# A CIN and top tower on one core: a 14th split tile, VectorE's rests in one block, rounded passes of two units ahead of a low pass

## The chip, the cores and the metric

One Trainium2 chip, one of its cores. The metric is the device time of one execution in microseconds, lower is better.

## The reference

For a batch of 1024, 32 embedding rows of 64 numbers are gathered by index from 32 tables. A compressed interaction network of two layers follows, and then a three-layer tower.

```python
e = stack([tbl_f[ids[:, f]] for f in range(32)])        # 1024 x 32 x 64
# layer 0: h = e.  layer 1: h = the first 64 rows of layer 0's output
z = einsum('bhd,bmd->bhmd', h, e)                       # every pair of fields
out = relu(einsum('bcd,oc->bod', z.reshape(...), W_i) + b_i)   # W0 128 x 1024, W1 128 x 2048
# the last 64 rows of layer 0 and all 128 of layer 1 are summed over d: 192 features
h = relu(concat([features, dense]) @ W_top1 + b_top1)   # 208 -> 512
h = relu(h @ W_top2 + b_top2); y = h @ W_top3           # 512 -> 256 -> 1
```

Everything is float32.

## The kernel before

**Tiling.** The batch is cut into 64 chunks of 16 samples, so a chunk has 16 x 64 = 1024 columns (`COLS`). Partitions hold pairs of fields. VectorE makes the products of a layer's input with shifted copies of the embeddings (`product`, L480, its instruction L512), a *unit* of two 128x1024 tiles at a time (`PAIR` = 2). Layer 1 has eight units, `("a", j)` and `("b", j)` for j = 0 to 3; kind a multiplies by `h_a`, kind b by `h_b`, both in PSUM. Layer 0 has two units, `("l0", 0)` and `("l0", 1)`, which multiply by `x4`, in SBUF, plus a small term of `squares`, which comes over DMA. The shifted copies of units with j below 2 are in `front` (double-buffered by the chunk's parity), the others in `back` (one buffer). TensorE multiplies the tiles by the weights (L620) and accumulates in `acc0` for layer 0 and `acc1` for layer 1.

**Whole and split tiles.** TensorE can take a tile *whole*, in float32, which shows in the profile as two matmul records for each half of 512 columns. Or the tile is *split*: ScalarE rounds it to fp32r (`high_part`, L715, the "high"), GpSimd or VectorE subtracts this from the tile (`low_part`, L330 and L544, the "low", which texts below call the rest), and TensorE runs three fp32r passes, high by `w_high`, high by `w_low` and low by `w_high`, one record for each half. `POOL_LOWS` and `DVE_LOWS` say which units are split, how many of their two tiles, and who makes the low: GpSimd for b0, b1, b2 and ("l0", 1), VectorE for a2, one tile of a3, and ("l0", 0). That makes 13 split tiles out of 20 in a chunk.

**Order.** Every engine runs a hand-written `step(c)` for chunks 1 to 63 (chunk 0 has its own code with half tiles, `FIRST`). In step c TensorE does layer 1 of chunk c and then layer 0 of chunk c+2 (`ahead(c)`). Between them stand semaphores that count units: `unit_made`, `high_made`, `pool_low_made`, `dve_low_made`, `unit_used`. Buffers are rings: four of `whole`, three of `cut` (units split in both tiles), three of `high` and `low`.

- VectorE: products b0, a0, b1, a1; `sums1` (L549), the reduction of layer 1's output of the chunk before; products b2, b3, a2, a3, ("l0", 0) of chunk c+2; low of a2; product ("l0", 1); low of a3; low of ("l0", 0).
- ScalarE: highs, in between `relu_out1` (L764, from `acc1` into the SBUF tile `relu1`), `square`, `sums0` (L752, sums of `acc0`'s features, four samples early and twelve at the end), `spread_b` (L733) and `spread_a` (L743), which write layer 0's relu of the next chunk into `h_b` and `h_a`.
- GpSimd: lows of b0, b1, b2, the row numbers (L300), `low_squares` (L338), four gathers (L318) for chunk c+3, and, once VectorE's low of ("l0", 0) is made, the low of ("l0", 1).
- SyncE's queue: load of `x4` (L398), of `front` in two parts after a0's and a1's products (L385), twelve moves of squares (L407), load of `back` after a3's product, four stores of gathered rows (L378).
- TensorE: `layer1` waits for `acc1_free` (the relu), then uses unit after unit, the high passes of a split unit directly followed by its low pass. `layer0` waits for `acc0_free` (the last of `sums0`).

After the steps come the tower's matmuls (L695).

## Time and profile before

| | |
|---|---|
| median of 3 runs | 2017.46 us (2017.29 to 2018.43) |
| profiled execution | 2018.02 us, of which the span from first to last instruction is 2016.2 us |
| TensorE matmul / weight load busy | 1997.4 us (99%) / 1311.2 us (65%) |
| VectorE / ScalarE / GpSimd busy | 1944.2 (96%) / 1615.0 (80%) / 1835.9 us (91%) |
| granted TensorE clock | 1.00 of full speed |

The matmul time is modelled for its ends, so consecutive matmuls overlap in the rows; the distance between two starts is the better measure of what one costs. The same holds for the other engines: a row's duration is some 0.1 us longer than its pitch. In the rows PE is TensorE, PEld its weight loads, DVE VectorE, ACT ScalarE, POOL GpSimd, SPq SyncE's queue.

### The profile page before, as it was taken

The numbers are of one execution on the slowest core, as the hardware profiler recorded it, in microseconds if no ns is written. First come the engines' busy times: TensorE is split into PE (matmuls) and PEld (weight loads), VectorE is DVE, ScalarE is ACT, GpSimd is POOL, SyncE is SP. The second block draws the span as 40 slices with busy tenths as digits, with TensorE's granted clock in tenths as the row PEclk, the third lists the DMA queues.
The fourth block names the chain that finished last, engine by engine and source line by source line (L and its number), as shares of the span: only waits on it lengthen the run. The fifth ranks groups of instructions, "written<-read, shape, count | busy, mean of one in ns | idle before, by whom it ended". The sixth has DMA issues, their size and how long they took to land.

```text
span 2016.2 us, 27061 instructions
## 1 busy us (share of the span) xinstructions
PE 1997.4 (99%) x6984; PEld 1311.2 (65%) x6984; DVE 1944.2 (96%) x912; ACT 1615.0 (80%) x3094; POOL 1835.9 (91%) x891
## 2 busy tenths in 40 slices
PE   7999999999999999999999999999999999999999
PEld 3566666666666666666666666666666666666664
DVE  5999999999999999999999999999999999999991
ACT  4878878878878878878878888788788788788772
POOL 3799999999999999999999999999999999999950
PEclk9999999999999999999999999999999999999999
DMA  7545555545555554554554555554555554555520
GB/s 224 204 172 190 185 171 180 195 171 178 191 176 173 191 181 170 187 188 166 185 194 166 180 199 167 173 205 167 171 199 175 171 199 174 173 190 184 173 106 0
DMA packets 106339, 355.09 MB, mean 176 GB/s; under 512 B 25938, under 2 KB 66802, under 8 KB 82131
## 3 DMA queue, kind: packets, MB, share of 16 engines
q1 hardware_dynamic: 96050, 343.34, 49.4%
q0 software_dynamic: 8192, 8.40, 1.8%
q10 hardware_dynamic: 2080, 3.17, 0.5%
q8 instruction: 7, 0.11, 0.0%
q14 instruction: 10, 0.07, 0.0%
HBM read 313.12 MB, written 16.78 MB: 164 GB/s over the span
## 4 chain that ended last, share of the span: by engine, by line
PE 94%; POOL 1%; ACT 1%; DMA 1%; issue 1%; SPq 1%; DVE 0%; ACTq 0%; POOLq 0%; DVEq 0%
PE acc L620 92%; POOL low L330 1%; PE acc L609 1%; PE h_a L695 1%; PE acc L695 1%; PE h_b L695 1%; POOL gath L318 1%; ACT acc L752 0%; ACT h_b L733 0%; DMA gath<-in_tables,rows_sb 0%; DMA front<-x_twice 0%; SPq L417 0%; ACT high L715 0%; DMA x<-x_twice 0%; DMA x_twice<-gath 0%
## 5 line engine op out<-in xcount | busy, mean ns | idle before, releaser
L330 POOL TENSOR_TENSOR low<-cut,high 128x1024 fp32r<-128x1024 f32 x504 | 1193.4, 2395 | 56.3 <-ACT high L715 45.4
L715 ACT ACTIVATE high<-cut 128x2048 fp32r<-128x2048 f32 x378 | 725.4, 1919 | 323.1 <-DVE cut L512 299.9
L620 PE MATMUL acc<-whole,w_sb 128*128 128x512 f32 x1764 | 797.6, 592 | 0.0
L318 POOL DMA_INDIRECT gath<-in_tables,rows_sb x256 | 593.3, 2318 | 70.6 <-issue 67.9
L620 PE MATMUL acc<-high,w_high 128*128 128x512 f32 x1512 | 552.6, 446 | 1.7 <-ACT relu L764 1.2
L620 PEld LDWEIGHTS acc<-whole,w_sb 128*128 128x128 f32 x1764 | 334.0, 189 | 321.1 <-issue 301.5
L620 PE MATMUL acc<-high,w_low 128*128 128x512 f32 x1512 | 468.7, 391 | 0.0
L620 PE MATMUL acc<-low,w_high 128*128 128x512 f32 x1512 | 405.5, 390 | 4.0 <-POOL low L330 4.0
L512 DVE TENSOR_TENSOR cut<-x,front 128x2048 f32<-128x2048 f32 x126 | 393.5, 3124 | 0.0
L620 PEld LDWEIGHTS acc<-high,w_high 128*128 128x128 f32 x1512 | 280.6, 189 | 151.2 <-issue 106.9
L620 PEld LDWEIGHTS acc<-low,w_high 128*128 128x128 f32 x1512 | 283.8, 188 | 65.5 <-POOL low L330 5.7
L620 PEld LDWEIGHTS acc<-high,w_low 128*128 128x128 f32 x1512 | 284.3, 188 | 62.7
L544 DVE TENSOR_TENSOR low<-cut,high 128x2048 fp32r<-128x2048 f32 x126 | 291.2, 2311 | 2.0 <-ACT high L715 2.0
L512 DVE TENSOR_TENSOR cut<-h_b,front 128x2048 f32<-128x2048 f32 x126 | 286.7, 2275 | 0.0
L752 ACT ACTIVATE acc<-acc,b_sb 64x64 f32<-64x64 f32 x1024 | 280.9, 275 | 7.2 <-PE acc L620 5.6
L512 DVE TENSOR_TENSOR whole<-h_a,front 128x2048 f32<-128x2048 f32 x126 | 286.5, 2274 | 0.0
L733 ACT ACTIVATE h_b<-acc,b_sb 32x1024 f32<-32x1024 f32 x252 | 270.3, 1073 | 3.9
L752 ACT ACTIVATION_READ_ACCUMULATOR acc<-acc,b_sb (+1 forms) x1024 | 210.4, 205 | 0.0
L512 DVE TENSOR_TENSOR cut<-h_a,back 128x2048 f32<-128x2048 f32 x63 | 143.2, 2273 | 0.0
L512 DVE TENSOR_TENSOR cut<-h_b,back 128x2048 f32<-128x2048 f32 x63 | 143.2, 2273 | 0.0
L512 DVE TENSOR_TENSOR whole<-h_b,back 128x2048 f32<-128x2048 f32 x63 | 143.2, 2273 | 0.0
L512 DVE TENSOR_TENSOR whole<-h_a,back 128x2048 f32<-128x2048 f32 x63 | 143.2, 2273 | 0.0
(62 smaller groups left out, 982.0 us busy)
## 6 DMA issues: line engine op xcount, KB each, us to landing
front<-x_twice SPq DMA_DIRECT2D x126, 1024.0 KB, 8.2
back<-x_twice SPq DMA_DIRECT2D x63, 2048.0 KB
x<-x_twice SPq DMA_DIRECT2D x63, 512.0 KB, 3.8
x_twice<-gath SPq DMA_DIRECT2D x256, 64.0 KB, 1.6
squares_parts<-squares_high SPq DMA_DIRECT2D x504, 32.0 KB
squares_parts<-squares_low SPq DMA_DIRECT2D x252, 32.0 KB
gath<-in_tables,rows_sb POOLq DMA_INDIRECT x256
back<-x_twice SPq DMA_DIRECT2D x8, 256.0 KB, 8.7
```

Source lines behind the costliest of these rows:

```text
L318: pool.indirect_dma_start(gath[p][:, j * DIM:(j + 1) * DIM], None, tables, bass.IndirectOffsetOnAxis(ap=rows_sb[p][:, j:j + 1], axis=0),). ...
L330: op = pool.tensor_tensor(l[:, e, :], made(c, unit)[:, e, :], h[:, e, :].bitcast(f32), ALU.subtract)
L512: dve.tensor_tensor(made(c, unit)[:, :, :], a, b, ALU.mult).then_inc(unit_made, 1)
L544: dve.tensor_tensor(l[:, 0:n, :], made(c, unit)[:, 0:n, :], h[:, 0:n, :].bitcast(f32), ALU.subtract).then_inc(dve_low_made, 1)
L609: last = pe.matmul(acc[:, half(h)], first_weights(unit, e), x[:, e, :], start=start and e == 0, stop=stop and e == PAIR - 1)
L620: last = pe.matmul(acc[:, cols], w, x[:, cols], start=start, stop=stop)
L695: last = pe.matmul(acc_top[n % TOPS][0:m, :], w, x, start=i == 0, stop=i == len(operands) - 1)
L715: act.activation(h[:, 0:n, :], made(c, unit)[:, 0:n, :], ACT.Copy).then_inc(high_made, 1)
L733: last = act.activation(h_b[g * FIELDS:(g + 1) * FIELDS, :], acc0[lo:lo + FIELDS, :], ACT.Relu, bias=b0_sb[lo:lo + FIELDS, 0:1])
L752: last = act.activation(cols, cols, ACT.Relu, bias=b0_sb[0:FEATS0, 0:1], accum_out=feats0[0:FEATS0, bass.ds(number(c) * CHUNK + b, 1)])
```

## The change

- ("a", 1) gets one split tile with VectorE's low: 14 split tiles, 6 whole ones. One-tile highs and lows get two buffers (`SINGLES`). Room comes from dropping `relu1`: `relu_out1` works in place in `acc1`, and `sums1` reads `acc1`. Layer 1 of the next chunk therefore waits for `summed1`, not for the relu.
- VectorE's order becomes b0, b1, `sums1`, b2, a0, a1, a2, a3, b3, ("l0", 0), ("l0", 1), and then its four lows in one block.
- For chunks from 3 on (`LIFTED`) ScalarE copies `x4` into `h_a` (`lift`), between a3's product and ("l0", 0)'s, and the layer-0 products read `h_a`. `spread_a` comes after both, at the end of ScalarE's step.
- `sums0` is done early, in two halves, ahead of the lift. Layer 0 waits for `h_a_ready` as well.
- TensorE takes high passes ahead of other units' low passes, with whole units between them.
- SyncE's `back` load waits for b3's product, now the last of layer 1's; its `front` loads wait for a0 and a1 as before, which now stand fourth and fifth. GpSimd's `low_squares` moves ahead of the low of b1.

```diff
-L1 = [("b", 0), ("a", 0), ("b", 1), ("a", 1), ("b", 2), ("b", 3), ("a", 2), ("a", 3)]
+L1 = [("b", 0), ("b", 1), ("b", 2), ("a", 0), ("a", 1), ("a", 2), ("a", 3), ("b", 3)]
+L1_USES = [("b", 0), ("a", 0), ("b", 1), ("b", 3), ("b", 2), ("a", 1), ("a", 2), ("a", 3)]
-DVE_LOWS = {("a", 2): 2, ("a", 3): 1, ("l0", 0): 2}
+DVE_LOWS = {("a", 1): 1, ("a", 2): 2, ("a", 3): 1, ("l0", 0): 2}
...
@@ gpsimd step
-                low_part(c, ("b", 1))
                 if exists(ahead(c)):
                     low_squares(ahead(c))
+                low_part(c, ("b", 1))
...
@@ sync step
-                    sp.wait_ge(unit_made, count(pairs, c, ("a", 3)))
+                    sp.wait_ge(unit_made, count(pairs, c, ("b", 3)))
                     load_back(after(c))
...
@@ vector
                 if unit == ("l0", 0):
-                    dve.wait_ge(x4_in, number(c) * 16)
+                    if is_lifted(c):
+                        dve.wait_ge(lifted, number(c) - (LIFTED - 1))
+                    else:
+                        dve.wait_ge(x4_in, number(c) * 16)
...
-                x = x4 if kind == "l0" else h_a if kind == "a" else h_b
+                x = h_b if kind == "b" else h_a if kind == "a" or is_lifted(c) else x4
...
             def sums1(c):
-                dve.wait_ge(acc1_free, number(c) + 1)
+                dve.wait_ge(relu1_made, number(c) + 1)
...
-                                  relu1[:, :].rearrange("p (b d) -> p b d", d=DIM),
+                                  acc1[:, :].rearrange("p (b d) -> p b d", d=DIM),
...
             def step(c):
                 product(c, ("b", 0))
-                product(c, ("a", 0))
                 product(c, ("b", 1))
-                product(c, ("a", 1))
                 sums1(before(c))
                 product(c, ("b", 2))
-                product(c, ("b", 3))
+                product(c, ("a", 0))
+                product(c, ("a", 1))
                 product(c, ("a", 2))
                 product(c, ("a", 3))
+                product(c, ("b", 3))
                 if exists(ahead(c)):
                     product(ahead(c), ("l0", 0))
+                    product(ahead(c), ("l0", 1))
+                low_part(c, ("a", 1))
                 low_part(c, ("a", 2))
-                if exists(ahead(c)):
-                    product(ahead(c), ("l0", 1))
                 low_part(c, ("a", 3))
                 if exists(ahead(c)):
                     low_part(ahead(c), ("l0", 0))
...
@@ tensor
             def layer0(c):
                 pe.wait_ge(acc0_free, number(c))
+                if not is_one(c):
+                    pe.wait_ge(h_a_ready, number(c) - 1)
...
             def layer1(c):
-                pe.wait_ge(acc1_free, number(c))
-                for unit in L1:
-                    use(c, unit, acc1, start=unit == L1[0], stop=unit == L1[-1])
+                pe.wait_ge(summed1, number(c))
+                high_use(c, ("b", 0), acc1, start=True)
+                high_use(c, ("b", 1), acc1)
+                low_use(c, ("b", 0), acc1)
+                whole_use(c, ("a", 0))
+                high_use(c, ("b", 2), acc1)
+                low_use(c, ("b", 1), acc1)
+                high_use(c, ("a", 1), acc1)
+                whole_use(c, ("b", 3))
+                low_use(c, ("b", 2), acc1)
+                low_use(c, ("a", 1), acc1)
+                high_use(c, ("a", 2), acc1)
+                high_use(c, ("a", 3), acc1)
+                low_use(c, ("a", 2), acc1)
+                low_use(c, ("a", 3), acc1, stop=True)
...
@@ scalar
+            def lift(c):
+                act.wait_ge(x4_in, number(c) * 16)
+                act.wait_ge(unit_made, count(pairs, c, ("a", 3), back=2))
+                act.activation(h_a[:, :], x4[:, :], ACT.Copy).then_inc(lifted, 1)
...
             def spread_a(c):
                 if is_one(c):
                     act.wait_ge(first_made, first(1, ("a", 3)))
+                elif exists(after(c)):
+                    act.wait_ge(unit_made, count(pairs, after(c), ("l0", 1)))
...
-                act.activation(relu1[:, :], acc1[:, :], ACT.Relu, bias=b1_sb[:, 0:1]).then_inc(acc1_free, 1)
+                act.activation(acc1[:, :], acc1[:, :], ACT.Relu, bias=b1_sb[:, 0:1]).then_inc(relu1_made, 1)
...
             def step(c):
+                relu_out1(before(c))
                 high_part(c, ("b", 0))
-                relu_out1(before(c))
                 high_part(c, ("b", 1))
                 if exists(ahead(c)):
                     square(ahead(c))
                 high_part(c, ("b", 2))
                 if exists(after(c)):
-                    sums0(after(c), 0, SUMS_EARLY)
+                    sums0(after(c), 0, CHUNK // 2)
+                high_part(c, ("a", 1))
+                if exists(after(c)):
+                    sums0(after(c), CHUNK // 2, CHUNK)
                 high_part(c, ("a", 2))
+                if exists(ahead(c)):
+                    lift(ahead(c))
+                high_part(c, ("a", 3))
                 if exists(after(c)):
                     spread_b(after(c))
-                high_part(c, ("a", 3))
                 if exists(ahead(c)):
                     high_part(ahead(c), ("l0", 0))
+                    high_part(ahead(c), ("l0", 1))
                 if exists(after(c)):
                     spread_a(after(c))
-                if exists(ahead(c)):
-                    high_part(ahead(c), ("l0", 1))
-                if exists(after(c)):
-                    sums0(after(c), SUMS_EARLY, CHUNK)
```

## Rows read from the trace of the kernel before

**Rows 1.** Windows, one step: PE, PEld, DVE, ACT, POOL busy; clock; DMA share, GB/s

```profile
1011.11:1041.50 30.39, 30.39 (x110) 20.27 (x109) 30.39 (x15) 25.18 (x49) 29.31 (x15) 1.00 0.51 181
```

**Rows 2.** Timeline of VectorE: start, duration, instruction; some rows of a step

```profile
1011.11 2.28 DVE L512 TENSOR_TENSOR cut<-h_b,front 128x2048 f32<-128x2048 f32 x1
...
1019.90 1.20 DVE L549 TENSOR_REDUCE feats<-relu 128x1024 f32 x1
...
1029.82 4.02 DVE L512 TENSOR_TENSOR cut<-x,front 128x2048 f32<-128x2048 f32 x1
...
1038.16 1.21 DVE L544 TENSOR_TENSOR low_one<-whole,high_one 128x1024 fp32r<-128x1024 f32 x1
1039.30 2.28 DVE L544 TENSOR_TENSOR low<-cut,high 128x2048 fp32r<-128x2048 f32 x1
1041.50 2.28 DVE L512 TENSOR_TENSOR cut<-h_b,front 128x2048 f32<-128x2048 f32 x1
```

**Rows 3.** Timeline of GpSimd over a step, the same instructions merged

```profile
1026.98 4.71 POOL L330 TENSOR_TENSOR low<-cut,high 128x1024 fp32r<-128x1024 f32 x2
1031.84 2.83 POOL L318 DMA_INDIRECT gath<-in_tables,rows_sb  x1 [0.16 <-issue]
...
1042.41 9.48 POOL L330 TENSOR_TENSOR low<-cut,high 128x1024 fp32r<-128x1024 f32 x4
...
1062.25 2.83 POOL L318 DMA_INDIRECT gath<-in_tables,rows_sb  x1 [0.16 <-issue]
```

**Rows 4.** Timeline near 99 us: a gather beside a VectorE product

```profile
97.85 2.27 DVE L512 TENSOR_TENSOR cut<-h_b,front 128x2048 f32<-128x2048 f32 x1
...
99.05 0.94 POOL L318 DMA_INDIRECT gath<-in_tables,rows_sb  x1 [0.30 <-issue]
```

**Rows 5.** Timeline of TensorE: layer 1 starts at 1020.50, layer 0 at 1044.81

```profile
1020.50 0.62 PE L620 MATMUL acc<-high,w_high 128*128 128x512 f32 x2
...
1023.22 3.60 PE L620 MATMUL acc<-whole,w_sb 128*128 128x512 f32 x8
...
1027.11 0.62 PE L620 MATMUL acc<-high,w_low 128*128 128x512 f32 x2
...
1044.81 0.72 PE L620 MATMUL acc<-high,w_high 128*128 128x512 f32 x2
```

**Rows 6.** Timeline of all engines at the start of a layer 0

```profile
1014.06 0.22 ACT L752 ACTIVATION_READ_ACCUMULATOR acc<-acc,b_sb  x1
...
1014.41 0.19 PEld L620 LDWEIGHTS acc<-high,w_high 128*128 128x128 f32 x1 [0.28 <-issue]
```

**Rows 7.** Timeline of TensorE: the start of chunk 1's layer 1

```profile
74.36 0.62 PE L620 MATMUL acc<-high,w_high 128*128 128x512 f32 x2
```

**Rows 8.** The chain that ended last: around chunk 63's layer 1

```profile
1957.10 1.12 ACT relu L764
...
1958.27 24.60 PE acc L620 x82
1982.87 3.44 PE h_a L695 x8
```

**Rows 9.** Timeline of ScalarE: some rows of a step

```profile
1029.68 4.33 ACT L733 ACTIVATE h_b<-acc,b_sb 32x1024 f32<-32x1024 f32 x4
1034.03 1.06 ACT L715 ACTIVATE high_one<-whole 128x1024 fp32r<-128x1024 f32 x1
...
1041.06 0.28 ACT L752 ACTIVATE acc<-acc,b_sb 64x64 f32<-64x64 f32 x1
...
1044.54 1.95 ACT L715 ACTIVATE high<-cut 128x2048 fp32r<-128x2048 f32 x1
```

**Rows 10.** Timeline of SyncE's queue in the same step

```profile
1048.32 2.75 SPq L385 DMA_DIRECT2D front<-x_twice  x2
1057.53 5.04 SPq L407 DMA_DIRECT2D squares_parts<-squares_high  x8
```

**Rows 11.** The tile front's loads from 100 to 1900 us

```profile
DMA to landing us min/median/max: 5.5/8.2/9.7
```

More of the change, by code:

```diff
@@ L36 @@
 FIRST = [(h, ("l0", j)) for h in range(HALVES0) for j in range(2)]
-FIRST += [(h, u) for h in range(HALVES0) for u in L1[:4]]
+FIRST += [(h, (k, j)) for h in range(HALVES0) for j in (0, 1) for k in "ba"]
 FIRST_FRONT = len(FIRST)
-FIRST += [(h, u) for h in range(HALVES0) for u in L1[4:]]
+FIRST += [(h, (k, j)) for h in range(HALVES0) for k in "ba" for j in (2, 3)]
 FIRST_SLOTS = 6
@@ L81, in dlrm_tower @@
         low = [sb(f"low{r}", [128, PAIR, COLS], f32r) for r in range(PARTS)]
-        high_one = sb("high_one", [128, 1, COLS], f32r)
-        low_one = sb("low_one", [128, 1, COLS], f32r)
-        relu1 = sb("relu1", [OUTS, COLS])
+        high_one = [sb(f"high_one{r}", [128, 1, COLS], f32r) for r in range(SINGLES)]
+        low_one = [sb(f"low_one{r}", [128, 1, COLS], f32r) for r in range(SINGLES)]
         squares = cut[RING_CUT - 1][0:FIELDS, 1, :]
@@ L162, in dlrm_tower @@
         h_b_ready = sem("h_b_ready")
+        lifted = sem("lifted")
         top_ready = sem("top_ready")
@@ L192, in dlrm_tower @@
         for k in range(1, CHUNKS):
-            order += [(k, u) for u in L1]
+            order += [(k, u) for u in L1_USES]
             order += [(k + 2, u) for u in L0] if k + 2 < CHUNKS else []
-        pairs = [x for x in order if x[1] != "squares"]
+        pairs = [(n, u) for n in (1, 2) for u in L0 if u != "squares"]
+        for k in range(1, CHUNKS):
+            pairs += [(k, u) for u in L1]
+            pairs += [(k + 2, u) for u in L0 if u != "squares"] if k + 2 < CHUNKS else []
         whole_units = [x for x in pairs if SPLIT.get(x[1]) != PAIR]
@@ L198, in dlrm_tower @@
         single_units = [x for x in pairs if SPLIT.get(x[1]) == 1]
-        split_units = [x for x in pairs if x[1] in SPLIT]
-        dve_lows = [x for x in pairs if x[1] in DVE_LOWS]
+        high_order = [u for u in L1 if u in SPLIT]
+        split_units = [x for x in pairs if x[0] in (1, 2) and x[1][0] == "l0"]
+        for k in range(1, CHUNKS):
+            split_units += [(k, u) for u in high_order]
+            split_units += [x for x in pairs if x[0] == k + 2 and x[1][0] == "l0"]
+        dve_lows = [(n, ("l0", 0)) for n in (1, 2)]
+        for k in range(1, CHUNKS):
+            dve_lows += [(k, ("a", 1)), (k, ("a", 2)), (k, ("a", 3))]
+            dve_lows += [(k + 2, ("l0", 0))] if k + 2 < CHUNKS else []
         pool_lows = [x for x in pairs if x[1] in POOL_LOWS]
@@ L213, in place, with is_lifted @@
             return at % n, (k - units[at - n][0], units[at - n][1]) if at >= n else None
+        def is_lifted(c):
+            return not isinstance(c[0], int) or number(c) >= LIFTED
         def first(h, unit):
@@ L240, in parts @@
                 return high[r], low[r], last
-            _, last = place(single_units, 1, c, unit)
-            return high_one, low_one, last
+            r, last = place(single_units, SINGLES, c, unit)
+            return high_one[r], low_one[r], last
         def cut_weights(unit):
@@ L604, in first_use @@
                 acc = acc0 if kind == "l0" else acc1
-                start, stop = unit in (L0[0], L1[0]), unit in (L0[-1], L1[-1])
+                start, stop = unit in (L0[0], FIRST[2 * HALVES0][1]), unit in (L0[-1], FIRST[-1][1])
                 x = first_slot(h, unit)
@@ L614, in first_squares @@
                 pe.wait_ge(first_squares_in, 16 * GROUPS)
-                pe.matmul(acc0[:, half(h)], w0_sq_sb[:, :], squares[:, half(h)], start=False, stop=False)
+                pe.matmul(acc0[:, half(h)], w0_sq_sb, squares[:, half(h)], start=False, stop=False)
             def banks(acc, w, x, start=False, stop=False):
@@ L621, in banks, with whole_use, high_use @@
                 return last
-            def use(c, unit, acc, start=False, stop=False):
-                n = SPLIT.get(unit, 0)
-                if not n:
-                    pe.wait_ge(unit_made, count(pairs, c, unit))
-                    for e in range(PAIR):
-                        last = banks(acc, w1_sb[:, WHOLE.index((unit, e)), :], made(c, unit)[:, e, :],
-                                     start and e == 0, stop and e == PAIR - 1)
-                    last.then_inc(unit_used, 1)
-                    return
-                high_p, low_p, _ = parts(c, unit)
+            def whole_use(c, unit):
+                pe.wait_ge(unit_made, count(pairs, c, unit))
+                for e in range(PAIR):
+                    last = banks(acc1, w1_sb[:, WHOLE.index((unit, e)), :], made(c, unit)[:, e, :])
+                last.then_inc(unit_used, 1)
+            def high_use(c, unit, acc, start=False):
+                n = SPLIT[unit]
+                high_p, _, _ = parts(c, unit)
                 pe.wait_ge(high_made, count(split_units, c, unit))
@@ L760, in relu_out1 @@
                 else:
-                    act.wait_ge(unit_used, count(order, c, L1[-1]))
-                if not is_zero(c):
-                    act.wait_ge(summed1, number(c))
-                act.activation(relu1[:, :], acc1[:, :], ACT.Relu, bias=b1_sb[:, 0:1]).then_inc(acc1_free, 1)
+                    act.wait_ge(unit_used, count(order, c, L1_USES[-1]))
+                act.activation(acc1[:, :], acc1[:, :], ACT.Relu, bias=b1_sb[:, 0:1]).then_inc(relu1_made, 1)
             act.wait_ge(w0_in, 48)
-            act.activation(w0_sq_parts[0:FIELDS, :], w0_sq_sb[:, :], ACT.Copy)
-            act.activation(w0_sq_parts[2 * FIELDS:, :], w0_sq_sb[:, :], ACT.Copy).then_inc(w_high_ready, 1)
+            act.activation(w0_sq_parts[0:FIELDS, :], w0_sq_sb, ACT.Copy)
+            act.activation(w0_sq_parts[2 * FIELDS:, :], w0_sq_sb, ACT.Copy).then_inc(w_high_ready, 1)
             act.wait_ge(w0_ready, 1)
```

23 lines of the change are left out of this document (14 added, 9 removed).

## The prediction

> **What bounds the kernel now.** I read the busy times of one step first: TensorE and VectorE are busy for all of its 30.39 us, GpSimd for 29.31 and ScalarE for 25.18 [rows 1]. Three full engines do not say which one sets the pace, so I then laid their timelines of a step side by side. Below, S is the moment at which VectorE starts the step's first product, ("b", 0).
>
> VectorE [rows 2]: S goes from 1011.11 to 1041.50, a step of 30.39, with no gap in it. A 128x2048 product or rest takes 2.20 from start to start (1039.30 to 1041.50; four products 8.79), a one-tile rest 1.14, and the reduce 1.13 (9.92 up to the layer-0 product, less four products). The odd row is the first layer-0 product, 4.02 long, whose operands both lie in SBUF. GpSimd's rests were running until 1031.69 [rows 3]; from there the product needed the usual 2.15. So it stood still while GpSimd read SBUF.
>
> GpSimd [rows 3]: the four gathers take 10.57 (1031.84 to 1042.41), though one alone takes 0.94 while VectorE multiplies out of PSUM [rows 4]; beside VectorE's SBUF-only work each ends about 0.94 after a boundary between VectorE's instructions. Then eight rests, the row numbers and the small squares_low take 19.7 (1042.41 to 1062.09, the 0.16 idle before the next gather taken off). The two engines thus hold a loop: VectorE's SBUF-only block from 1031.69 to 1041.50 (9.81), one gather's end (0.91), GpSimd's rests (19.7), and the product is free again: 30.4.
>
> TensorE [rows 5]: twelve fp32r matmuls take 2.72, 0.227 each; eight f32 and two fp32r take 3.89, so an f32 one is 0.429. Layer 1 has 28 and 54: 12.01 + 12.28 = 24.29, against 24.31 seen. Layer 0's 26 take the other 6.08 of the step; at 0.23 they make 5.98. The missing 0.1 is the wait for acc0: TensorE's load at 1014.41 comes 0.13 after ScalarE's last sum is read [rows 6]. TensorE's own need is 30.27, only 0.12 under the loop.
>
> **The change, part by part.**
>
> *One more split tile.* ("a", 1) tile 0 turns 4 f32 matmuls into 6 fp32r: -1.716 + 1.365 = -0.35. Layer 1 becomes 24 x 0.429 + 60 x 0.2275 = 23.94, the step 29.92. The other order of passes loads as many weights as matmuls and adds none.
>
> *VectorE.* Ten products, all with PSUM as one source (8 as now, 2 because x is lifted into h_a): 21.98; rests 2 x 1.14 + 2 x 2.20 = 6.68; reduce 1.13: 29.79, now under TensorE by 0.13. The lifted products I price as h_a's, 2.20. The reduce now reads PSUM; no row shows that. Its bounds are no extra, as a rest out of SBUF and a product out of PSUM both last 2.28 [rows 2], and 0.08, the distance between a row's duration and its pitch; I take none. The Trainium skill, "VectorE: DVE Perf Modes", section "The TRN2 errata", gives VectorE a fixed term of 120 cycles from PSUM against 58 from SBUF. By that, the two products and the reduce would cost 0.19 more, VectorE would stand at 29.98 and the whole about 4 us above my sum; the equal rows speak against it.
>
> *GpSimd.* Its rests begin at S, as now, since ("l0", 1) still waits for VectorE's last rest. They end at S+19.8. VectorE's SBUF-only block now starts behind ten products and the reduce, at S+23.1, so no rest of GpSimd meets it (2.4 each if one did), two or three gathers run at 1.24 apiece, and the last ends by S+27.5. The loop above is gone; GpSimd waits some 2 us per step.
>
> *ScalarE.* New: a lift of 128x1024 and a second one-tile round. The round's row is 1.06 [rows 9]; the lift is bounded by that and by the 1.12 of the 128x1024 relu [rows 8], and I take 1.1. 25.18 + 2.1 is 27.3 of 29.9. It is hidden if its order fits. Let TensorE start layer 0 of the next chunk p after S. ScalarE's relu starts at S+p; b0, b1, squares, b2, sixteen sums, a1, a2 and the lift follow, with one wait, at b2, for layer 0's last use at S+p+6.0. From there it is b2 1.9, sums 16 x 0.29 (twelve from 1041.06 to 1044.54), a1 1.0, a2 1.9 and the lift: S+p+16.5. VectorE wants it at S+18.72, so p may be up to 2.2. The relu must be in for the reduce at S+4.4: p up to 3.1. From below: TensorE's rest pass of ("a", 1) comes 23.6 after its layer-0 start and needs VectorE's rest at S+24.3: p at least 0.7; GpSimd's ("l0", 1) rest at S+4.8 against S+p+5.0: p above -0.2. This leaves 0.7 to 2.2 without a stall on either side. Past 2.2 it is VectorE that waits, which has 0.13 per step to spare; TensorE does not. After b3's product (S+18.7) come h_b's 4.35, two rounds and h_a's spread, 6.05 together (the 7.03 from 1034.03 to 1041.06 less a one-tile round): h_a and acc0 are ready at S+29.2, before layer 0 wants them at S+p+29.9.
>
> *SyncE.* The front loads wait for ("a", 0) and ("a", 1), made at S+9.93 and S+12.12 instead of S+4.4 and S+8.8; now they are issued at about S+6.8 and S+9.0 [rows 10], the first behind the store and x. They land a median 8.2 after issue (5.5 to 9.7) [rows 11], so at S+18.2 and S+20.4; wanted at S+18.72 and S+20.92. Both edges run 21.2 plus the landing time round the step. x's load is no longer directly ahead of them, which helps; the twelve squares moves, now from S+16.0 on, come directly behind the second load, which may hurt. The back load goes behind ("b", 3), at the same S+18.7, and is needed only 16 us later.
>
> *acc1.* Layer 1 now waits for relu plus reduce, not the relu alone. Inside the loop layer 0 covers them: the reduce ends at S+5.5 and layer 0 at S+p+6.0. At the end nothing does: layer 1 of chunk 63 follows that of chunk 62 directly, today behind the relu alone (1957.10, then 1958.27) [rows 8]; the reduce and a hand-off add 1.25.
>
> **The sum.** Today layer 1 of chunk 1 starts at 74.36 [rows 7] and that of chunk 62 ends at about 1956.9, a hand-off before the relu's 1957.10 [rows 8]: 1882.5. Matmuls are 62 x 24.29 + 61 x 5.98 = 1870.8 of it; the other 11.7 is the 0.1 per step and waits for GpSimd's rests in the first steps, each in front of a low pass; the order with two high passes ahead of the first low one covers these. With no wait left: 62 x 23.94 + 61 x 5.98 = 1849.1, to 1923.4. Relu, reduce and hand-offs 2.6: 1926.0. Layer 1 once more, 24.60 of today less 0.35: 1950.3. The tower as now, 2016.2 - 1982.87 = 33.3: span 1983.6. Outside the span lie 1.8 (2018.02 less 2016.2), and the runs' median lies 0.56 under the profiled run: 1984.9. I add 1.5 for the first steps, where GpSimd's rests start 2 late and hold ("l0", 1)'s product by 0.9, and where front loads landed slowest: 1986.5, or 1.5% faster. A difference within 0.2% (4 us) can't be told from none.
>
> **Rivals.**
>
> *TensorE never waits* (the forecast): 1983 to 1992. For it: every bound above holds for p between 0.7 and 2.2, and a TensorE-bound step drifts into that stretch from either side. Against it: VectorE's slack is only 0.13. Chance 0.60.
>
> *VectorE stays the pace, mildly.* A reduce that costs 0.1 more, a lift or a front load that is late by some tenths, make a step of 30.0 to 30.3; each 0.1 above 29.92 costs 6.1 us: 1992 to 2012. The Trainium skill's term for PSUM, above, falls here, at the lower end. Chance 0.23.
>
> *No measurable change.* The step stays at 30.33 to 30.45 because a one-sided lateness eats all, say ScalarE's lift at S+19.2: 2013 to 2021. Chance 0.06.
>
> *Front loads too late, slower.* Place: the ("l0", 1) product. If the squares moves share the queue with the second front load and it lands after L, the step is 21.2 + L. It decides from L = 9.3 on; at 9.7, the slowest seen, 30.9, so 1984.9 + 61 x 0.98 = 2045. For it: the first load is issued 3 later than now, the second 3 later with its use 4 earlier. Against it: nothing else of size is under way then. Chance 0.08.
>
> *Even less than the sum*, under 1983: 0.03.
>
> **How the numbers follow.** The range reaches from 1982 to 2008: the forecast's cases and most of the mild ones, 0.8. Faster 0.86, same 0.06, slower 0.08.
>
> **What would show it.** Right: layer-0 products at 2.27 and no row of 4.0; steps of 29.9 between ("b", 0) starts; GpSimd idle near 2 per step, waiting for VectorE's low; TensorE without idle rows from 75 to the end of chunk 62's layer 1, then one wait of about 2.5 before chunk 63's. Wrong: TensorE waiting for summed1 or a low part each step; VectorE idle for a front load or the lift; a VectorE rest of 4 us, which would mean that it met GpSimd after all.

## The result, and the profile after

The changed kernel takes 1990.17 us (median of 4 runs, 1990.0 to 1991.06) against 2017.65 for the kernel before (2017.29 to 2018.43): the ratio is 0.9866, 95% interval 0.9853 to 0.9878. It is faster by 1.3%. The forecast was 1986.5, with a range of 1982 to 2008. The profiled execution took 1990.17 as well, with a span of 1988.3, so 1.87 lies outside the span.

One step first, as in [rows 1]: step length, then the busy time of TensorE, its weight loads, VectorE, ScalarE and GpSimd, then the granted clock, the DMA share and GB/s. S, the start of VectorE's ("b", 0) product, goes from 1024.72 to 1054.70.

```profile
1024.72:1054.70 29.98, 29.98 (x112) 20.71 (x111) 29.88 (x17) 26.89 (x51) 23.71 (x14) 1.00 0.53 184
```

TensorE is still busy for the whole step, but the step is 0.4 shorter. GpSimd's 29.31 has become 23.71 with the same instructions; ScalarE rose from 25.18 to 26.89. The VectorE timeline of this step, against [rows 2]:

```profile
1024.72 4.48 DVE L530 TENSOR_TENSOR cut<-h_b,front 128x2048 f32<-128x2048 f32 x2
1029.12 1.21 DVE L567 TENSOR_REDUCE feats<-acc 128x1024 f32 x1
...
1041.24 2.28 DVE L530 TENSOR_TENSOR whole<-h_b,back 128x2048 f32<-128x2048 f32 x1
1043.62 4.49 DVE L530 TENSOR_TENSOR cut<-h_a,front 128x2048 f32<-128x2048 f32 x2
1048.03 1.22 DVE L562 TENSOR_TENSOR low_one<-whole,high_one 128x1024 fp32r<-128x1024 f32 x1
1049.16 2.28 DVE L562 TENSOR_TENSOR low<-cut,high 128x2048 fp32r<-128x2048 f32 x1
```

The two layer-0 products now take 4.49 together; one of them alone took 4.02. The four rests stand in one block from 1048.03 to 1054.70, and none is stretched. GpSimd in the same step, against [rows 3]:

```profile
1025.05 4.78 POOL L345 TENSOR_TENSOR low<-cut,high 128x1024 fp32r<-128x1024 f32 x2 [4.98 <-DVE low L562]
1030.07 4.81 POOL L345 TENSOR_TENSOR low<-cut,high 128x1024 fp32r<-128x1024 f32 x2 [0.25 <-ACT high L751]
...
1035.67 9.46 POOL L345 TENSOR_TENSOR low<-cut,high 128x1024 fp32r<-128x1024 f32 x4
1045.27 0.96 POOL L333 DMA_INDIRECT gath<-in_tables,rows_sb  x1
...
1049.03 1.03 POOL L333 DMA_INDIRECT gath<-in_tables,rows_sb  x1 [0.30 <-issue]
```

The rests end at 1045.13, before VectorE's SBUF-only block starts at 1048.03. The gathers take 0.94 to 1.03 instead of up to 2.83, and GpSimd then waits 4.98 for VectorE's last rest. The loop of [rows 3] is gone. The page puts that wait at 303.1 us over 61 steps.

ScalarE and TensorE, the rows that fix p, the distance from S to TensorE's layer-0 start:

```profile
1027.08 1.09 ACT L805 ACTIVATE acc<-acc,b_sb 128x1024 f32<-128x1024 f32 x1 [2.11 <-PE acc L638]
...
1042.32 1.06 ACT L776 ACTIVATE h_a<-x 128x1024 f32<-128x1024 f32 x1
```

```profile
1026.88 0.62 PE L638 MATMUL acc<-high,w_high 128*128 128x512 f32 x2
...
1032.85 0.62 PE L638 MATMUL acc<-high,w_high 128*128 128x512 f32 x2
```

Layer 0 starts at 1026.88, so p = 2.16. Layer 0 takes 5.97, and layer 1 the rest of the step, 24.0. The lift ends at 1043.38; VectorE, free at 1043.44, starts at 1043.62. After the first step p was still smaller, and for six steps S came every 29.79, which is VectorE's own pace; from then on S came every 29.97 on average, which is TensorE's.

SyncE's queue, against [rows 10], and the page's row on the front loads, against the median of [rows 11]:

```profile
1029.03 0.65 SPq L413 DMA_DIRECT2D x<-x_twice  x1
1034.89 2.73 SPq L400 DMA_DIRECT2D front<-x_twice  x2
1037.76 5.07 SPq L422 DMA_DIRECT2D squares_parts<-squares_high  x8
```

```profile
front<-x_twice SPq DMA_DIRECT2D x126, 1024.0 KB, 5.5
```

x's load now goes out 5.9 ahead of the front's, and a front load lands 5.5 after its issue instead of 8.2.

The end of the chain that ended last, against [rows 8]:

```profile
72.60 1853.45 PE acc L638 x6798
...
1927.09 1.91 ACT high L751
1929.00 0.14 issue
1929.13 25.91 PE acc L638 x84
1955.05 3.44 PE h_a L731 x8
```

From 72.60 to 1926.05 the chain is TensorE alone, with no wait in it. Then comes one wait of 3.08, and a last layer 1 of 25.91, though one inside the loop takes 24.0. Windows of 1 us over its start show one part of the reason; the column to read is the clock, the third number from the right:

```profile
1930.00:1931.00 1.00, 1.00 (x5) 0.82 (x4) 1.00 (x2) 1.00 (x2) 1.00 (x1) 0.71 0.00 0
1931.00:1932.00 1.00, 1.00 (x3) 0.73 (x3) 1.00 (x1) 1.00 (x1) 1.00 (x2) 0.50 0.00 0
...
1933.00:1934.00 1.00, 1.00 (x4) 0.77 (x3) 1.00 (x1) 0.00 (x0) 1.00 (x2) 0.59 0.00 0
```

The granted clock falls to 0.50 (1.2 GHz) for some 3.3 us, shortly after the wait, and then is back at 1.00 (2.4 GHz). The other part is GpSimd's rest of b0. It can start only when the pass does, because it waits for the same rounding:

```profile
1929.13 14.16 POOL L345 TENSOR_TENSOR low<-cut,high 128x1024 fp32r<-128x1024 f32 x6 [15.76 <-ACT high L751]
```

```profile
1934.48 1.09 PE L638 MATMUL acc<-low,w_high 128*128 128x512 f32 x4
```

Two of the six take 4.75, so b0's rest is there at 1933.9. At full clock TensorE would have wanted it at 1932.8, 3.64 after the start, and would have stood still for 1.1. The slow matmuls filled that time. The section on the experiments comes back to it with e1's trace.

Against the forecast's span of 1983.6 the measured 1988.3 splits like this:

| stretch | forecast | measured | difference |
|---|---|---|---|
| start of chunk 1's layer 1 | 74.36 | 73.63 | -0.7 |
| from there to the end of chunk 62's layer 1 | 1849.1 | 1852.4 | +3.3 |
| wait ahead of chunk 63's layer 1 | 2.6 | 3.1 | +0.5 |
| chunk 63's layer 1 | 24.25 | 25.91 | +1.7 |
| tower | 33.3 | 33.25 | 0 |

### The profile page after: what moved, and what is told of

It reads as the page before. It is cut to its first block, busy times and chain, and to the rows that moved or that the text cites. A ratio compares the mean times of both kernels' runs of the same rounds, so it can differ in the third digit from the quotient of the medians.

```text
span 1988.3 us, 27624 instructions
## 1 busy us (share of the span) xinstructions
PE 1972.2 (99%) x7110; PEld 1338.4 (67%) x7110; DVE 1912.4 (96%) x976; ACT 1719.6 (86%) x3219; POOL 1503.3 (76%) x891
## 4 chain that ended last, share of the span: by engine, by line
PE 98%; ACT 1%; DMA 0%; POOL 0%; ACTq 0%; issue 0%; POOLq 0%
PE acc L638 95%; PE acc L627 1%; PE acc L698 1%; PE h_a L731 1%; PE acc L731 1%; PE h_b L731 1%; DMA w_sb<-in_w_whole 0%; ACT high L751 0%; POOL low L345 0%; ACT acc L795 0%; ACT h_b L769 0%; ACT h_a L786 0%; PE acc L633 0%; ACT x L877 0%; ACTq L738 0%
## 5 line engine op out<-in xcount | busy, mean ns | idle before, releaser
L345 POOL TENSOR_TENSOR low<-cut,high 128x1024 fp32r<-128x1024 f32 x504 | 1198.5, 2413 | 365.0 <-DVE low L562 303.1
L638 PE MATMUL acc<-whole,w_sb 128*128 128x512 f32 x1512 | 679.2, 592 | 0.0
L638 PE MATMUL acc<-high,w_high 128*128 128x512 f32 x1512 | 495.7, 409 | 3.1 <-ACT high L751 3.1
L638 PEld LDWEIGHTS acc<-whole,w_sb 128*128 128x128 f32 x1512 | 285.8, 189 | 286.5 <-issue 271.3
L638 PE MATMUL acc<-low,w_high 128*128 128x512 f32 x1512 | 458.7, 425 | 1.4 <-POOL low L345 1.4
L333 POOL DMA_INDIRECT gath<-in_tables,rows_sb x256 | 254.1, 993 | 69.3 <-issue 59.1
L795 ACT ACTIVATE acc<-acc,b_sb 64x64 f32<-64x64 f32 x1024 | 286.6, 283 | 5.6 <-PE acc L638 5.6
L530 DVE TENSOR_TENSOR cut<-h_a,front 128x2048 f32<-128x2048 f32 x122 | 273.7, 2285 | 4.7
L795 ACT ACTIVATION_READ_ACCUMULATOR acc<-acc,b_sb (+1 forms) x1024 | 220.6, 215 | 0.0
L805 ACT ACTIVATE acc<-acc,b_sb 128x1024 f32<-128x1024 f32 x64 | 69.6, 1088 | 148.5 <-PE acc L638 148.5
L562 DVE TENSOR_TENSOR low_one<-whole,high_one 128x1024 fp32r<-128x1024 f32 x126 | 156.0, 1238 | 0.0
```

The source lines that it names most:

```text
L333: pool.indirect_dma_start(gath[p][:, j * DIM:(j + 1) * DIM], None, tables, bass.IndirectOffsetOnAxis(ap=rows_sb[p][:, j:j + 1], axis=0),). ...
L345: op = pool.tensor_tensor(l[:, e, :], made(c, unit)[:, e, :], h[:, e, :].bitcast(f32), ALU.subtract)
L530: dve.tensor_tensor(made(c, unit)[:, :, :], a, b, ALU.mult).then_inc(unit_made, 1)
L562: dve.tensor_tensor(l[:, 0:n, :], made(c, unit)[:, 0:n, :], h[:, 0:n, :].bitcast(f32), ALU.subtract).then_inc(dve_low_made, 1)
L638: last = pe.matmul(acc[:, cols], w, x[:, cols], start=start, stop=stop)
L795: last = act.activation(cols, cols, ACT.Relu, bias=b0_sb[0:FEATS0, 0:1], accum_out=feats0[0:FEATS0, bass.ds(number(c) * CHUNK + b, 1)])
```

## Experiments

Theory A is the forecast's: after the change TensorE's own matmuls set the step (29.97), VectorE stands just below (29.79), and the old loop between VectorE's SBUF-only instructions and GpSimd's reads is gone. The rivals: the gain comes from the new order alone; from the missing stall alone; or from the cheaper matmuls alone.

**e1_thirteen: the new order without the fourteenth tile.**

```diff
-DVE_LOWS = {("a", 1): 1, ("a", 2): 2, ("a", 3): 1, ("l0", 0): 2}
+DVE_LOWS = {("a", 2): 2, ("a", 3): 1, ("l0", 0): 2}
...
-                low_use(c, ("a", 1), acc1)
+                whole_use(c, ("a", 1))
...
```

The making of that tile's high and low is taken out as well.

> The changed kernel with (a, 1) whole again: 13 split tiles, all else as changed. Theory A (the changed kernel is paced by the sum of TensorE's matmuls): a step goes from 29.97 to 30.31 us, +0.345 x 62, so 1990.2 + 21 = 2011 us, and TensorE stays without waits. Theory B (VectorE paces it): VectorE loses a rest of 1.13 per step, so 1990 or less.

Measured: 2012.83, ratio 0.9978 (0.9969 to 0.9988). The step is 30.30 with TensorE busy throughout and VectorE busy for 28.85 of it. The change without its fourteenth tile is worth 0.2%: it removes the loop's 30.4 but runs at once into TensorE's 30.3.

**e5_before_from_psum: the kernel before with its layer-0 products out of PSUM.** They read h_a without any lift of x, so layer 0 multiplies the wrong operand. VectorE's order stays as before; ScalarE's `spread_a` moves behind its rounding of ("l0", 1).

```diff
-                x = x4 if kind == "l0" else h_a if kind == "a" else h_b
+                x = h_b if kind == "b" else h_a if kind == "a" or is_lifted(c) else x4
...
```

> The kernel before, with its layer-0 products reading h_a in PSUM from chunk 3 on, without a copy of x into it (so layer 0 multiplies the wrong operand), and h_a's spread behind ScalarE's round of (l0, 1). Theory A (the VectorE-GpSimd loop paced the kernel before, with TensorE 0.12 under it): the 4 us row is gone, gathers are shorter, TensorE paces at 30.28: 0.12 x 60 = 7 us less, 2008 to 2011. Rival (the loop hid more than that): under 2000.

Measured: 2009.41, ratio 0.996 (0.9946 to 0.9974). The two steps looked at are 30.33 and 30.25, the average is 30.30, and TensorE is busy throughout. The stall itself is not gone, though. The 4 us row of the product is, but the rest behind it now meets GpSimd's reads, and a gather still takes up to 2.83:

```profile
1020.80 2.28 DVE L515 TENSOR_TENSOR cut<-h_a,front 128x2048 f32<-128x2048 f32 x1
1023.00 3.88 DVE L547 TENSOR_TENSOR low<-cut,high 128x2048 fp32r<-128x2048 f32 x1
```

What changed is that VectorE no longer sets the pace. Its first steps there come every 29.1 to 29.4 (that rest takes 2.6 to 3.0 in them), and only later does it fall back to TensorE's 30.30. TensorE has no wait from 150 to 1850 us. So the loop of the kernel before was worth about 0.1 per step, and then TensorE's need was the limit, close to the forecast's 30.27. The expected shorter gathers did not come.

**e6_before_fourteen: the cheaper matmuls alone.** The kernel before, with ("a", 1) split and its rest on VectorE behind b2's product.

```diff
-DVE_LOWS = {("a", 2): 2, ("a", 3): 1, ("l0", 0): 2}
+DVE_LOWS = {("a", 1): 1, ("a", 2): 2, ("a", 3): 1, ("l0", 0): 2}
...
                 product(c, ("b", 2))
+                low_part(c, ("a", 1))
                 product(c, ("b", 3))
...
```

> The kernel before, with tile 0 of (a, 1) split as well and its rest made by VectorE behind b2's product, in the middle of GpSimd's rests; nothing else of the change. Theory A: slower, although TensorE has 0.35 us per step less. The rest waits at least for the end of GpSimd's instruction: step 30.4 + 1.1 + up to 2.4, 2090 to 2240; if VectorE gets in only where GpSimd's row of rests ends, up to 8 us more, 2500. Rival (VectorE's rest costs its 1.1 at most, or TensorE paces): 2000 to 2085.

Measured: 2092.87, ratio 1.0374 (1.0357 to 1.0391). VectorE's timeline shows the new rest:

```profile
1058.02 2.27 DVE L512 TENSOR_TENSOR cut<-h_b,back 128x2048 f32<-128x2048 f32 x1
1060.22 2.07 DVE L544 TENSOR_TENSOR low_one<-whole,high_one 128x1024 fp32r<-128x1024 f32 x1
1062.21 2.28 DVE L512 TENSOR_TENSOR whole<-h_b,back 128x2048 f32<-128x2048 f32 x1
```

A rest of 1.21 takes 2.07 while GpSimd reads SBUF beside it. The step is 31.65 on average. TensorE's matmuls were cheaper by 0.35 per step, as in the change, and the kernel lost 3.7%. So the split is worth something only with the room on VectorE that the rest of the change makes.

**e2_no_lift: the change with the layer-0 products out of SBUF.**

```diff
         def is_lifted(c):
-            return not isinstance(c[0], int) or number(c) >= LIFTED
+            return False
...
```

> The changed kernel without the copy of x into h_a: the layer-0 products read x out of SBUF as before. Theory A: the first one is wanted at S+18.7, while GpSimd's rests run until S+20.5, so it stands still for about 1.9 and the step is 29.8 + 1.9 = 31.6 us: 1990 + 61 x 1.65 = 2090. Rival (which memory the product reads is of no account, only the order is): ScalarE has 1.1 less, 1990.

Measured: 2089.11, ratio 1.0355 (1.0337 to 1.0372). VectorE's timeline:

```profile
1033.36 6.02 DVE L530 TENSOR_TENSOR cut<-x,front 128x2048 f32<-128x2048 f32 x2
```

The pair takes 6.02 instead of 4.49, the step is 31.6, and TensorE waits 80.9 us in 61 waits for VectorE's low_one. The lift is thus not a side matter: it carries more (5%) than the whole change gains. The Trainium skill, "SBUF — State Buffer", section "Who interferes with whom", says that a VectorE instruction with two SBUF inputs contends with a GpSimd instruction that reads SBUF. The trace agrees: 4.02 against 2.15 in the kernel before, 6.02 against 4.49 here.

**e4_less_pe: how far below TensorE does VectorE stand?** The change without the w_low pass of the one-tile units, so part of the product is left out.

```diff
-                    banks(acc, w_l, high_p[:, e, :])
+                    if n == PAIR:
+                        banks(acc, w_l, high_p[:, e, :])
```

> The changed kernel without the high-by-w_low passes of the two one-tile units: 4 fp32r matmuls per step are left out, 0.91 us. Theory A: TensorE needs 29.06 and VectorE, at 29.79, takes over: 0.17 x 54 = 9 us less, 1980 to 1982, with steps of 29.79. Theory B (VectorE already paces): no change, 1990. If ScalarE's chain paced it: no change either.

Measured: 1979.38, ratio 0.9811 (0.9794 to 0.9827). One step of it:

```profile
1021.52:1051.31 29.79, 29.35 (x108) 19.85 (x107) 29.79 (x17) 27.07 (x50) 23.78 (x14) 1.00 0.53 185
```

Four matmuls per step fewer (0.91), and the step falls by 0.18 only, to 29.79, where VectorE has no gap. That is VectorE's own pace, to the hundredth of the forecast.

**e9_front_late: how much slack have the front loads?**

```diff
-                    sp.wait_ge(unit_made, count(pairs, c, ("a", 1)))
+                    sp.wait_ge(unit_made, count(pairs, c, ("a", 3)))
                     load_front(ahead(c), 1)
```

> The changed kernel with the second front load (and the moves of squares behind it) waiting for a3's product instead of a1's, 4.4 us later. Theory: the load lands 5.8 after issue, at S+22.5, where its product wants it at S+20.9, so the step is 16.6 + 5.8 + 0.1 + 8.87 = 31.4 us, 1990 + 61 x 1.4 = 2076. Rival (the edge has slack): 1990.

Measured: 2068.55, ratio 1.0254 (1.0237 to 1.0271). The steps are 31.0 to 31.6, on average 31.26 where I had expected 31.4. VectorE's timeline in one of 31.40:

```profile
1024.09 2.28 DVE L530 TENSOR_TENSOR cut<-h_a,front 128x2048 f32<-128x2048 f32 x1
1027.90 2.29 DVE L530 TENSOR_TENSOR cut<-h_a,front 128x2048 f32<-128x2048 f32 x1 [1.52 <-DMA front<-x_twice]
```

The rival "front loads too late, slower" names a real mechanism: VectorE's 29.79 and its wait of 1.6 (from 1026.29, where it would be free, to 1027.90) make that step. In the change it stayed away because the loads land early.

**e8_x_ahead: why do they land early?**

```diff
-                    sp.wait_ge(unit_made, count(pairs, after(c), ("l0", 1)))
-                    load_x4(ahead(c))
                     sp.wait_ge(unit_made, count(pairs, c, ("a", 0)))
+                    load_x4(ahead(c))
                     load_front(ahead(c), 0)
```

> The changed kernel with x's load put back directly ahead of the next front's two loads (behind a0) on SyncE's queue. Theory (x's load just ahead is what made the front loads land late in the kernel before): the loads land in about 8 us instead of 5.5; a 2.5 us later front still leaves VectorE's layer-0 products in time or up to 0.2 us late per step: 1990 to 2003. Rival: the place of x's load has nothing to do with it; the landing stays at 5.5 and the time at 1990.

Measured: 2068.62 (2059.42 to 2075.85), ratio 1.0258 (1.0218 to 1.0298). The page of this run has

```profile
front<-x_twice SPq DMA_DIRECT2D x126, 1024.0 KB, 7.9
```

and VectorE's timeline of a step

```profile
1024.63 2.29 DVE L529 TENSOR_TENSOR cut<-h_a,front 128x2048 f32<-128x2048 f32 x1 [1.19 <-DMA front<-x_twice]
```

The cause is shown: with x's load directly ahead, the median landing goes from 5.5 back to 7.9. This run's trace has the landings of the first load of each pair alone; for the first loads of the changed kernel the median is 4.9. My price for it was far too low: the result is 3.9% above the change, where I had expected at most 0.7%. Two things were wrong in it. The second load of the pair lands later than that median: it is issued at 1014.81, and VectorE, which waits for it, starts at 1024.63, so it took up to 9.8. And VectorE has no time to give: it is busy for 29.79 of 29.97, so a load that is 1.2 late makes the step 1.1 longer. Over the run the steps go from 29.8, where the first load landed in 5.5 to 6.4, to 32.4. So the gain of the change rests on the place of x's load, and the prediction put no price on it.

**e3_low_behind_high: how much does the order of TensorE's passes carry?** Each low pass directly behind its high pass, b1 ahead of a0.

```diff
                 high_use(c, ("b", 0), acc1, start=True)
-                high_use(c, ("b", 1), acc1)
                 low_use(c, ("b", 0), acc1)
+                high_use(c, ("b", 1), acc1)
+                low_use(c, ("b", 1), acc1)
                 whole_use(c, ("a", 0))
...
```

> The changed kernel with each low pass of layer 1 directly behind its high passes, whole units in between. Theory A: in mid-kernel VectorE's and GpSimd's rests are ready by then, within 0.1 us per step (GpSimd's rest of b0 at S+10.1, wanted at S+10.0); only the first steps lose 1 to 3 us: 1990 to 1999. Rival (the order of passes is what hides the rests): 0.5 us or more per step, 2020 or more.

Measured: 2251.77, ratio 1.1161 (1.1142 to 1.118). That is 250 us above the expectation. The timeline of TensorE and a window of the same kernel:

```profile
1004.93 2.07 PE L638 MATMUL acc<-low,w_high 128*128 128x512 f32 x4 [2.51 <-POOL low L345]
...
1039.72 1.20 PE L638 MATMUL acc<-low,w_high 128*128 128x512 f32 x4 [2.52 <-POOL low L345]
```

```profile
1005.00:1006.00 1.00, 1.00 (x3) 0.81 (x4) 1.00 (x2) 1.00 (x3) 1.00 (x1) 0.50 0.85 311
```

TensorE waits 2.5 per step for GpSimd's low of b1. GpSimd:

```profile
1029.34 4.79 POOL L345 TENSOR_TENSOR low<-cut,high 128x1024 fp32r<-128x1024 f32 x2 [5.05 <-ACT high L751]
...
1034.94 2.42 POOL L345 TENSOR_TENSOR low<-cut,high 128x1024 fp32r<-128x1024 f32 x1
```

This is a closed chain that I had not seen: TensorE's layer-1 end, ScalarE's relu (1.0), its rounding of b0 (2.0), GpSimd's low of b0 (4.75), row numbers and squares (0.85), the low of b1 (4.77). That is 13.4 from TensorE's layer-1 end to b1's low, and this order wants it 5.98 + 1.82 + 0.91 + 1.82 = 10.5 after that end, or a little later. The changed kernel's order wants it after 15.8. The wait also cost clock: behind the first of the two waits shown it fell to 0.50, behind the second it stayed at 1.00, and the steps vary between 33.2 and 34.8. Over the run TensorE's waits for GpSimd's lows come to 159.8 of the 262 us by which this version is slower than the change, and the mean granted clock of 0.97 over 2250 us comes to some 67 more.

**e10_one_unit: the same chain, tested by its numbers.** One unit at a time, but b1 behind a0.

```diff
                 high_use(c, ("b", 0), acc1, start=True)
-                high_use(c, ("b", 1), acc1)
                 low_use(c, ("b", 0), acc1)
                 whole_use(c, ("a", 0))
+                high_use(c, ("b", 1), acc1)
+                low_use(c, ("b", 1), acc1)
                 high_use(c, ("b", 2), acc1)
-                low_use(c, ("b", 1), acc1)
+                low_use(c, ("b", 2), acc1)
...
```

> The changed kernel with TensorE's layer-1 passes one unit at a time (b0 high and low, a0, b1 high and low, b2 high and low, b3, a1, a2, a3), nothing else changed. Theory (the chain from TensorE's layer-1 end through ScalarE's relu and rounding of b0 to GpSimd's lows paces such an order): GpSimd's low of b2 is ready about 18.1 us after TensorE's layer-1 end, and this order wants it after about 16.7; the missing 1.5 us comes in every step, so a step takes about 31.4 and the whole about 2078, and TensorE's waits for GpSimd's lows, some 1.5 us each, are the largest of its waits; if the granted clock falls in these waits it is more. Rival 1: what cost the earlier reordering its 4 us per step was the low pass behind its own high pass as such; then this one too stands near 2250. Rival 2: the order doesn't matter as long as the lows keep VectorE's order; then 1990.

Measured: 2100.73, ratio 1.0412 (1.0395 to 1.0429), a step of 31.69. TensorE's and GpSimd's rows:

```profile
1027.69 1.20 PE L638 MATMUL acc<-low,w_high 128*128 128x512 f32 x4
...
1037.95 1.20 PE L638 MATMUL acc<-low,w_high 128*128 128x512 f32 x4 [1.05 <-POOL low L345]
```

```profile
1028.44 9.46 POOL L345 TENSOR_TENSOR low<-cut,high 128x1024 fp32r<-128x1024 f32 x4
```

The wait stands where the chain puts it, at b2's low, and not at b1's. It comes 18.3 after TensorE's layer-1 end (1019.6); I had 18.1. Both rivals are out: neither 2250 nor 1990. The size was 23 us short, in part because b0's low, which I had not checked, is late as well (0.2), and because the four matmuls behind each of the two waits take 1.04 instead of 0.91. The granted clock stayed at 1.00 in every window of that step.

**e7_tail and e11_tail_filled: the end.** e7 lets ScalarE round b0 and b1 ahead of the relu in the last step alone.

```diff
-                relu_out1(before(c))
+                last = not exists(after(c))
+                if not last:
+                    relu_out1(before(c))
                 high_part(c, ("b", 0))
                 high_part(c, ("b", 1))
+                if last:
+                    relu_out1(before(c))
```

> The changed kernel, and in the very last step ScalarE rounds b0 and b1 ahead of layer 1's relu of the chunk before. Theory (TensorE's one long wait is for relu and then the round of b0, not for relu and reduce, and the late round also holds GpSimd's rests in chunk 63): the wait falls from 3.45 to 2.5, and about 1.5 of the 2.0 inside the last layer 1 goes: 1990.2 - 2.5 = 1987.7. Rival: the reduce is what is waited for, no change.

Measured: 1989.31, ratio 0.9862 (0.9845 to 0.9878). The chain of waits:

```profile
1925.45 1.10 ACT acc L805
1926.57 1.24 DVE feats L567
```

Now the last wait is the relu and the reduce, which is what the prediction had summed. But the clock fell all the same, to 0.50 from 1930 to 1932, and the last layer 1 stayed at 25.91, so the time is 1.6 above the expected 1987.7. Here the fall's 1.7 is as large as the whole excess, and nothing else is late: GpSimd starts on b0's rest at 1921.53, long before the pass.

In the change GpSimd can't, and e1's trace shows what follows. Its last layer 1 follows the same wait, 3.10, with the clock at 1.00:

```profile
1952.56 0.70 PE L637 MATMUL acc<-high,w_high 128*128 128x512 f32 x2 [3.10 <-ACT high L749]
...
1957.38 1.19 PE L637 MATMUL acc<-low,w_high 128*128 128x512 f32 x4 [0.87 <-POOL low L345]
```

```profile
1953.00:1954.00 1.00, 1.00 (x6) 0.81 (x5) 1.00 (x2) 1.00 (x1) 1.00 (x1) 1.00 0.00 0
```

TensorE then waits for GpSimd's rest of b0, whose pass starts 4.82 after the layer's start. In the change it starts 5.35 after, without a wait; at full clock and with no wait it would be 3.64. So of the 1.7 in the change about 1.2 is b0's rest coming late, which the slow matmuls hide, and the clock added about 0.5.

e11 adds work for TensorE in e7's wait:

```diff
+                if not exists(after(c)):
+                    pe.wait_ge(acc0_free, CHUNKS)
+                    pe.wait_ge(h_a_ready, CHUNKS - 1)
+                    for _ in range(3):
+                        pe.matmul(acc0[:, 0:BANK], w1_sb[:, 0, :], w1_sb[:, 0:BANK // OUTS, :], start=True, stop=True)
                 layer1(c)
```

> The changed kernel with two edits in its last step alone: ScalarE rounds b0 and b1 ahead of the relu (as in the run e7_tail), and TensorE fills its wait ahead of the last layer-1 pass with three f32 matmuls into the free accumulator acc0, whose result nobody reads. Theory (the granted clock halves because TensorE has idled some 3 us, and that halved stretch makes the last layer-1 pass 25.9 instead of 24.25 us): the clock stays at 1.00 in that pass, the pass takes about 24.2, and the time is about 1987.6, that is 1.7 less than e7_tail's 1989.3. Rival: the clock falls there for another reason, at the same place in the run; then the time is e7_tail's 1989.3.

Measured: 1987.78 (1987.68 to 1987.84), ratio 0.9852 (0.9836 to 0.9869). The chain of waits and one window:

```profile
1925.88 2.57 PE acc L716 x6
1928.46 24.15 PE acc L638 x84
```

```profile
1931.00:1932.00 1.00, 1.00 (x6) 0.84 (x5) 1.00 (x1) 1.00 (x1) 0.40 (x1) 1.00 0.00 0
```

The clock stays at 1.00 and the pass takes 24.15. So without the idle stretch the fall at this place in the run is gone. That such a stretch always brings it does not follow: e1's, of 3.10, did not. Nor does the record settle what the fall costs from run to run: one of e7's four executions has a mean clock of 1.000 and took 1989.43, no less than the others. This is the fastest version of the study by its median, 1.5 below e7 and 2.4 below the change; the intervals of the ratios to the kernel before overlap, and what tells the versions apart is the length of the pass.

## Why the prediction was right, and where it missed

**What bounded the kernel before.** Right. The loop of VectorE's SBUF-only block and GpSimd's reads, 30.4, stood just above TensorE's 30.27. With the product out of PSUM (e5) and with the new order (e1) the step is 30.30, and TensorE has no wait; its own need was thus 0.03 above the 30.27 of the sum.

**TensorE's step.** Forecast 29.92, measured 29.97. The step was to be without a wait, and it is: one stretch of chain, 1853.45 long. The sum of the matmuls was 0.046 short per step, and 61 of these make 2.8. The miss is in layer 1, 24.00 where I had 23.94: less 24 f32 matmuls of 0.429, its 60 fp32r ones come to 0.2284 each where I took 0.2275. Layer 0, priced at 0.23 each, took 5.97 instead of 5.98. This term is the largest miss. The other 0.5 of that stretch stays open.

**VectorE's step.** 29.79 forecast, 29.79 in six early steps and in e4. The product with the lifted operand costs 2.20, and the reduce out of PSUM has a pitch of 1.13, as it had out of SBUF. The Trainium skill, "VectorE: DVE Perf Modes", section "The TRN2 errata", has 120 fixed cycles from PSUM against 58 from SBUF; these rows don't show that difference, and the step would have been 0.19 longer by it.

**ScalarE.** Right, including the window for p. The upper end of it was 2.2, set by the lift at S+p+16.5; the steady p is 2.16 and the lift ends at S+18.66, as the formula gives it. TensorE's pace is slower than VectorE's, so p grows until VectorE has to wait for something, and the lift is what it meets.

**GpSimd.** Right in kind: no rest meets the block. Its rests end at S+20.4 (forecast S+19.8), the gathers by S+25.3 (forecast S+27.5), since none is held for long; so its wait is 5.0 and not 2. That cost nothing in the loop; for the end see below.

**SyncE.** The first load's issue was forecast at S+9.9 and is at S+10.2 (1034.89). The landing was taken as 8.2 and was 5.5. The sentence that x's load is no longer directly ahead "helps" was right, but stood without a number. By 8.2, both loads would have had less than 0.5 to spare. e8, whose median is 7.9, shows that a median is the wrong number here: the second load took up to 9.8, and the prediction's own formula, 21.2 plus the landing time, gives 31.0 with it, where the step of the trace took 31.07. So the formula holds. But by it a load sets the step from a landing of 8.7 on (29.92 less 21.2); the 9.3 of the prediction is only where the kernel becomes slower than the one before, and the change stood nearer to this edge than a median landing told.

**The end.** "Relu, reduce and hand-offs 2.6" is the term whose content was wrong: ScalarE's relu now stands ahead of its rounding of b0 (1.91), and TensorE waits for both, 3.1. The reduce (1.24) runs beside the rounding. e7 puts the reduce back in the last place. The late rounding has a second price, which the sum took as nothing: GpSimd's rest of b0 is late too, and the last layer 1 is 1.7 longer than 24.25. About 1.2 of this is that rest and about 0.5 the halved clock, by the comparison with e1. The trace before could not show the clock's part, since the wait there was 1.2 long and the pass behind it took 24.60.

**The allowance.** The 1.5 added for the first steps and slow landings was not what came. Layer 1 of chunk 1 started 0.7 early, and landings were short. It covered a part of the misses above by luck: they come to 4.7 in the span, and the forecast missed by 3.7. The 0.56 that the prediction took off between the profiled run and the median did not come either, as both are 1990.17.

**What the rivals left out.** Two mechanisms of large price had no place in the prediction: the chain behind the relu (e3, e10: 12% and 4% slower than the kernel before, and the late rest at the end of the change itself) and the size of what x's load does to the loads behind it (e8: 2.6% slower than the kernel before, 3.9% slower than the change). The change stands on the good side of both; the prediction said of the order of passes only that it covers the waits of the first steps, and of x's load only that its place helps.

## What to carry to other kernels

When two engines are full within 1% of each other, a cheaper operation on one is worth what the other has free and no more: here the split cost 3.7% without the room on VectorE and gave 1.1% with it, and e4 shows that VectorE gives only another 0.18 per step. Follow each order of passes as a closed chain from one step's end to the next and compare "ready" with "wanted" for every part of it, since wanting one part about 3 us before it can be ready cost 12%, a part of it through the clock, and nothing in a trace without waits shows that edge. At a place where TensorE must wait for some 3 us, read the granted clock of the pass behind it, and fill the wait if it falls; but look first whether another input of that pass would have been late anyway, as the slow clock then costs less than it seems.

## What the runs showed of the hardware

**The clock.** Behind an idle stretch of TensorE the granted clock fell to 0.50 for some 3 us in the change (3.09 idle), in e7 (2.44), behind one of e3's two waits shown (2.51) and once in e8 (1.98). It didn't in e1 (3.10), behind e3's other wait (2.52), in the kernel before (1.2) or in e10 (1.05), nor when the wait was filled with matmuls in e11. So idle stretches of 2 to 3.1 us brought the fall in some places and not in others. At 0.50, two fp32r matmuls lie 0.85 apart instead of 0.46. The Trainium skill, "TensorE: Matmul & The Clock Gate", section "Part 1: The HAM clock gate", says that the throttled state is the default and activity releases it; e11 agrees, as its filled stretch stays at 1.00.

**GpSimd's gathers.** Beside VectorE's SBUF-only instructions a gather issue took up to 2.83 or 3.03 and ended about 0.94 after a boundary between two of them; beside its products out of PSUM it takes 0.94 to 0.96. The one gather that now reaches into the block, 1049.03 with 1.03, ends 0.9 after VectorE's boundary at 1049.16. The same four gathers took 10.57 before and take 4.8 now.

**Loads.** A load of the front (1 MB) lands in a median 5.5 with nothing directly ahead of the pair, and in 7.9 to 8.2 with x's 512 KB load directly ahead on the same queue; in the kernel before, the pair issued at 1018.10 and 1020.14 landed in 5.5 and 5.9 too, so it is a spread that widens, not a fixed surcharge.
